# Tiles with one neighbour per node without a mix, even streams of gathers and counts, and powers for pairs of tiles

**Trace summary.** The page is one execution under the profiler, slowest core; times in us unless marked ns, Lnnn a source line. Parts: engine busy times, 40 slices in busy tenths (PEclk is TensorE's granted clock), DMA queues, the critical chain, the costliest instruction groups (busy, mean ns, idle before and its releaser), DMA issues. The chain is left out here.

```text
span 1758.3 us, 27231 instructions
## 1 busy us (share of the span) xinstructions
PE 1697.5 (97%) x8922; PEld 899.1 (51%) x8923; DVE 1431.5 (81%) x3288; ACT 1035.3 (59%) x1605; POOL 1344.6 (76%) x1511
## 2 busy tenths in 40 slices
PE   4999999999999999899999999999998999999996
PEld 2555555555555555455555554555554455555553
DVE  8999999878996666688888878887887888888873
ACT  3666666666666666555655656665565565656562
POOL 5777788778777776888878778877878778878861
PEclk8999999999999999999999999999999999999998
DMA  5455555555555554334444444444444444444440
GB/s 165 162 172 173 168 177 176 181 176 169 178 170 179 175 173 150 123 113 133 139 140 129 140 132 134 145 133 130 144 138 131 134 152 146 154 145 143 157 131 36
DMA packets 85396, 261.36 MB, mean 149 GB/s; under 512 B 20962, under 2 KB 20962, under 8 KB 85256
## 3 DMA queue, kind: packets, MB, share of 16 engines
q0 software_dynamic: 83440, 256.77, 45.4%
q1 hardware_dynamic: 1817, 2.86, 0.5%
HBM read 173.82 MB, written 102.60 MB: 157 GB/s over the span
## 5 line engine op out<-in xcount | busy, mean ns | idle before, releaser
L904 PE MATMUL bank<-weights,turned 128*128 128x512 f16 x3128 | 741.9, 380 | 2.7 <-ACT turned L396 2.7
L341 POOL DMA_INDIRECT out_dram<-result,ids x391 | 402.5, 1029 | 144.2 <-issue 96.0
L319 POOL DMA_INDIRECT rows<-in_x_dram,ids x391 | 419.3, 1072 | 100.2 <-issue 83.3
L904 PEld LDWEIGHTS bank<-weights,turned 128*128 128x128 f16 x3128 | 288.9, 98 | 391.7 <-ACT turned L396 73.2
L396 ACT ACTIVATE turned<-bank 128x512 f16<-128x512 f32 x391 | 233.3, 597 | 322.9 <-PE bank L928 321.4
L779 DVE TENSOR_TENSOR turned<-bank,turned 128x512 f16<-128x512 f32 x391 | 268.6, 687 | 142.4 <-ACT turned L396 141.7
L795 DVE SCALAR_TENSOR_TENSOR result<-bank,fold,bias 128x512 f32<-128x512 f32 x391 | 289.2, 740 | 96.9 <-PE bank L942 96.8
L410 ACT ACTIVATE h<-rows,norm 128x512 f32<-128x512 f32 x391 | 315.0, 806 | 65.1 <-DVE norm L844 56.0
L319 POOL DMA_INDIRECT rows<-in_x_dram,src_ids x259 | 268.8, 1038 | 79.2 <-issue 70.0
L938 PE MATMUL bank<-weights,mix_turned 128*128 128x512 f16 x1312 | 310.0, 379 | 1.2 <-ACT mix_turned L430 1.2
L430 ACT ACTIVATE mix_turned<-bank 128x512 f16<-128x512 f32 x164 | 97.8, 597 | 295.8 <-PE bank L914 295.8
(11 more groups left out here) (183 smaller groups left out, 1090.4 us busy)
## 6 DMA issues: line engine op xcount, KB each, us to landing
rows<-in_x_dram,ids POOLq DMA_INDIRECT x391, 3.5
out_dram<-result,ids POOLq DMA_INDIRECT x391
rows<-in_x_dram,src_ids POOLq DMA_INDIRECT x259, 3.5
raw_w<-in_L_gnn_W_r_dram SPq DMA_DIRECT2D x1, 1024.0 KB, 5.5
raw_w<-in_L_gnn_W_l_dram SPq DMA_DIRECT2D x1, 1024.0 KB, 7.7
dst_parts<-in_dst_dram SPq DMA_DIRECT2D x1, 293.0 KB, 3.3
bias<-in_L_gnn_b_l_dram SPq DMA_DIRECT2D x1, 256.0 KB, 7.9
zone_buffer<-zone_keys SPq DMA_DIRECT2D x2, 48.0 KB, 1.8
```

The costliest lines, as they stand in the source:

```text
L319: pool.indirect_dma_start(out=rows[:, row % RING, :], out_offset=None, in_=x[:, :], in_offset=bass.IndirectOffsetOnAxis(ap=index, axis=0), ...
L341: pool.indirect_dma_start(out=out[:, :], out_offset=bass.IndirectOffsetOnAxis(ap=ids[:, c:c + 1], axis=0), in_=result[:, (k - 2) % RESULTS ...
L904: pe.matmul(out_banks[k % 4][:, :], turned[:, k % 2, 0, f, :], weights[:, 0, part, f, :], start=False, stop=False, skip_group_check=True)
```

**Starting point.**

- time, median of 3 runs: 1760.3 us (1760.07 to 1760.87)
- profiled execution: 1759.8 us, span 1758.3 us
- mean granted TensorE clock: 0.991
- TensorE busy: 1697.5 us (97%)
- VectorE busy: 1431.5 us (81%)
- GpSimd busy: 1344.6 us (76%)
- ScalarE busy: 1035.3 us (59%)
- gathers and stores by GpSimd: 391 + 259 gathers, 391 stores, about 1.03 to 1.07 us each

**Reference program.**

```python
def _layernorm(x, axis=-1, eps=1e-05):
    m = jnp.mean(x, axis=axis, keepdims=True)
    v = jnp.var(x, axis=axis, keepdims=True)
    return (x - m) / jnp.sqrt(v + eps)

h = jnp.maximum(_layernorm(x, axis=-1), 0.0)
x_l = h @ W_l.T + b_l
agg = jax.ops.segment_sum(x_l[src], dst, num_segments=N_NODES)
deg = jax.ops.segment_sum(jnp.ones_like(src, dtype=x.dtype), dst, num_segments=N_NODES)
out = x + agg / jnp.maximum(deg, 1.0)[:, None] + h @ W_r.T
```

**Change tried.**

- Plan: the rows are one stream. The row up to which VectorE has counted, and GpSimd has gathered, is set for each step, and the stream is smoothed backwards so that one step takes at most a given number of rows. Powers and shifts go by groups of four alone tiles or two joined ones. The ring of gathered rows grows from 24 to 32.
- Tiles with one slot ("uniform"): a node without a neighbour gathers its own row a second time, so both shares are 1/2 for every node. VectorE makes no mix; TensorE transposes the neighbour's row as it stands, and the own row goes through a third weight set, W_r + W_l / 2. The second set becomes W_l / 2, and shares elsewhere are doubled.
- The third set: four VectorE operations add half of W_l to W_r, sixteen transposes by TensorE, four copies by ScalarE, four subtractions by VectorE, at four more steps among the alone tiles. The ring for normed neighbour rows takes over the memory of the raw weights.

```diff
-RING = 24
+RING = 32
 HS_RING = 8
 RESULTS = 4
-ALONE_AHEAD, JOINED_AHEAD = 11, 6
-ALONE_STATS, JOINED_STATS = 8, 4
-GROUP = 4
+FIRST_STEP = -11
+COUNTED_AHEAD, GATHERED_AHEAD = 5, 3
+GROUP, PAIR = 4, 2
...
+        ends = [1] + list(range(GROUP, self.alone, GROUP)) + list(range(self.alone, tiles, PAIR)) + [tiles]
+        self.groups = [(a, z) for a, z in zip([0] + ends, ends) if z > a]
+        self.counted = self.smoothed(
+            {k: max([0] + [self.row[z] for a, z in self.groups if a <= k + COUNTED_AHEAD])
+             for k in range(FIRST_STEP, tiles + 1)},
+            lambda k: 1 + (k >= 96 and k % 8 == 0) if k < self.alone else max(1, min(4, 5 - self.sums(k + 1))))
+        self.gathered = self.smoothed(
+            {k: self.counted[min(k + GATHERED_AHEAD, tiles)] for k in range(FIRST_STEP, tiles + 1)},
+            lambda k: 1 + (k >= 96 and k % 8 == 0) if k < self.alone else 4)
...
+    def smoothed(self, wanted, most):
+
+        done = dict(wanted)
+        for k in range(self.tiles, FIRST_STEP, -1):
+            done[k - 1] = max(done[k - 1], done[k] - most(k))
+        return done
+
+    def sums(self, k):
+        return self.slots[k] if self.is_joined(k) and self.slots[k] > 1 else 0
+
+    def rows_of(self, done, k):
+
+        return range(done.get(k - 1, 0), done[min(k, self.tiles)] if k >= FIRST_STEP else 0)
+
+    def groups_at(self, k):
+
+        return [(a, z) for a, z in self.groups if self.counted.get(k - 1, 0) < self.row[z] <= self.counted.get(k, 0)]
+
+    def tile_of(self, row):
+
+        k = max(t for t in range(self.tiles) if self.row[t] <= row)
+        return k, row - self.row[k]
+
+    def uniform(self, k):
+        return self.is_joined(k) and self.slots[k] == 1
...
-                u = k + JOINED_STATS - 1
-                span = (u, u + 1) if plan.is_joined(u) else None
-                first_row, n_rows = (plan.row[u], 1 + plan.slots[u]) if span else (0, 0)
-                u = k + ALONE_STATS - 1
-                if plan.is_alone(u) and plan.group(u):
-                    span = plan.group(u)
-                    first_row, n_rows = span[0], span[1] - span[0]
-                if span:
-                    r = slice(first_row, first_row + n_rows)
-                    pool.wait_ge(moments_done, span[1])
-                    pool.tensor_scalar(spread[:, k % 2, 0:n_rows], moments[:, r, 1], EPS, SCALE ** -2, ALU.add, ALU.mult)\
-                        .then_inc(spread_done, span[1] - span[0])
+                groups = plan.groups_at(k - 1)
+                for a, z in groups:
+                    r, n = slice(plan.row[a], plan.row[z]), plan.row[z] - plan.row[a]
+                    pool.wait_ge(moments_done, plan.row[z])
+                    if plan.groups.index((a, z)) >= 2:
+                        pool.wait_ge(rstd_done, plan.row[plan.groups[plan.groups.index((a, z)) - 2][1]])
+                    pool.tensor_scalar(spread[:, plan.groups.index((a, z)) % 2, 0:n], moments[:, r, 1], EPS, SCALE ** -2,
+                                       ALU.add, ALU.mult).then_inc(spread_done, n)
 
                 if plan.is_tile(k - 2):
                     pool.wait_ge(evicted, k - 1)
@@ -343,30 +369,28 @@
                         in_=result[:, (k - 2) % RESULTS, :], in_offset=None, bounds_check=last_row, oob_is_err=False)\
                         .then_inc(stored[(k - 2) % RESULTS], 16)
 
-                if span:
-                    pool.wait_ge(spread_done, span[1])
-                    pool.tensor_tensor(norm[:, r, 0], spread[:, k % 2, 0:n_rows], power[:, 0:n_rows], ALU.pow)\
-                        .then_inc(rstd_done, span[1] - span[0])
-
-                u = k + ALONE_AHEAD
-                if plan.is_alone(u):
-                    if u == 0:
+                for a, z in groups:
+                    r, n = slice(plan.row[a], plan.row[z]), plan.row[z] - plan.row[a]
+                    pool.wait_ge(spread_done, plan.row[z])
+                    pool.tensor_tensor(norm[:, r, 0], spread[:, plan.groups.index((a, z)) % 2, 0:n], power[:, 0:n],
+                                       ALU.pow).then_inc(rstd_done, n)
+
+                for row in plan.rows_of(plan.gathered, k):
+                    u, i = plan.tile_of(row)
+                    c = plan.column[u]
+                    if row == 0:
                         pool.wait_ge(ring_in, 16)
                     if u < ZONE_AT:
                         pool.wait_ge(ids_ready, u // 8 + 1)
                     elif u == ZONE_AT:
                         pool.wait_ge(zone_ready, 1)
-                    gather(plan.row[u], ids[:, u:u + 1])
-
-                u = k + JOINED_AHEAD
-                if plan.is_joined(u):
-                    if u == ALONE:
+                    elif row == plan.row[ALONE]:
                         pool.wait_ge(lists_done, 1)
-                    c = plan.column[u]
-                    gather(plan.row[u], ids[:, c:c + 1])
-                    for i in range(plan.slots[u]):
-                        place = c - ALONE if i == 0 else TILES - 1 - c
-                        gather(plan.row[u] + 1 + i, src_ids[i][:, place:place + 1])
+                    if i == 0:
+                        gather(row, ids[:, c:c + 1])
+                    else:
+                        place = c - ALONE if i == 1 else TILES - 1 - c
+                        gather(row, src_ids[i - 1][:, place:place + 1])
...
+                if u == ALONE:
+                    act.wait_ge(w_turned, 3 * FC)
                 if n >= HS_RING:
-                    act.wait_ge(added, n - HS_RING + 1)
+                    v = max(t for t in range(ALONE, TILES) if plan.hs[t] <= n - HS_RING)
+                    if plan.uniform(v):
+                        act.wait_ge(mix_turned_done, v - ALONE + 1)
+                    else:
+                        act.wait_ge(added, plan.adds[v] + n - HS_RING - plan.hs[v] + 1)
...
-                if k - 1 in WL_STEPS:
-                    f = WL_STEPS.index(k - 1)
-                    act.wait_ge(w_turned, FC + f + 1)
-                    act.activation(weights[:, 1, 0, f, :], mix_banks[f % 2][:, :], ACT.Copy, scale=wscale[:, :])\
-                        .then_inc(w_hi, 1)
+                if k - 1 in W_STEPS:
+                    n = W_STEPS.index(k - 1)
+                    act.wait_ge(w_turned, FC + n + 1)
+                    act.activation(weights[:, 1 + n // FC, 0, n % FC, :], mix_banks[n % 2][:, :], ACT.Copy,
+                                   scale=wscale[:, 1 - n // FC:2 - n // FC]).then_inc(w_hi, 1)
...
-                then(dve.tensor_scalar(own_share[:, :], share[:, :], -1.0, None, ALU.add))
+                then(dve.tensor_scalar(own_share[:, :], share[:, :], -1.0, 2.0, ALU.add, ALU.mult))
+                then(dve.tensor_scalar(share[:, :], share[:, :], 2.0, None, ALU.mult))
+                then(dve.scalar_tensor_tensor(lone_src[:, :], kind[:, 0:UNIFORM], float(REACH), ids[:, ALONE:ALONE + UNIFORM],
+                                              ALU.is_ge, ALU.mult))
+                then(dve.scalar_tensor_tensor(src_ids[0][:, 0:UNIFORM], kind[:, 0:UNIFORM], float(REACH),
+                                              src_ids[0][:, 0:UNIFORM], ALU.is_lt, ALU.mult))
+                yield
+                ready()
+                then(dve.tensor_tensor(src_ids[0][:, 0:UNIFORM], src_ids[0][:, 0:UNIFORM], lone_src[:, :], ALU.add))
...
-                u = k + ALONE_STATS
-                if not plan.is_alone(u):
-                    u = k + JOINED_STATS if plan.is_joined(k + JOINED_STATS) else None
-                if u is not None:
-                    first_row, n_rows = plan.row[u], 1 + plan.slots[u]
-                    dve.wait_ge(rows_in[first_row % RING], 16 * (first_row // RING + 1))
-                    dve.bn_stats(stats[:, u % 2, 0, :], rows[:, first_row % RING, :]).then_inc(stats_done, 1)
+                fresh = plan.rows_of(plan.counted, k)
+
+                def count(some):
+
+                    for row in some:
+                        dve.wait_ge(rows_in[row % RING], 16 * (row // RING + 1))
+                        dve.bn_stats(stats[:, k % 2, row - fresh[0], :], rows[:, row % RING, :]).then_inc(stats_done, 1)
+
+                count(fresh[0:1])
 
                 if plan.is_tile(k - 1):
                     e = k - 1
@@ -795,43 +836,30 @@
                     dve.scalar_tensor_tensor(result[:, e % RESULTS, :], out_banks[e % 4][:, :], fold[:, :], bias[:, :],
                                              ALU.mult, ALU.add).then_inc(evicted, 1)
 
+                for a, z in plan.groups_at(k - 2):
+                    r = slice(plan.row[a], plan.row[z])
+                    dve.wait_ge(rstd_done, plan.row[z])
+                    for t in range(a, z):
+                        if plan.sums(t):
+                            c, w = plan.column[t] - ALONE, slice(plan.row[t], plan.row[t + 1])
```

(158 more changed lines are left out.)

9 lines of the change are left out of this document (5 added, 4 removed).

**Outcome.** Faster: a run takes 0.71% less time than it did.

The changed kernel took 1748.0 us (median of 4 runs, 1747.3 to 1749.6) where the kernel before took 1760.6 us in the same comparison: 0.9929 of the time, 95% interval 0.9915 to 0.9944, so 12.6 us or 0.7% faster. The prediction was 1747 us.

What follows compares the result with a forecast made beforehand. The prediction took the matrix engine (TensorE) as the bound, with only its idle stretches to win: of 15.0 plus 3.6 us recoverable it expected 17, minus 3.9 us, leaving 13 us: 1747 us, range 1738 to 1757.

Steps and rivals of the forecast that it cites:

- the wait: From 700 to 1690 us: 15.0 us of TensorE idle for VectorE's mix_turned, the longest traced to GpSimd's norm behind gathers.
- 3.6 us for the granted clock: In a later stretch with a many-neighbour tile: granted clock falls to 0.94, worth about another 3.6 us.
- the cure in the joined stage: Joined tiles: spreading gathers and counting evenly takes away the mix_turned idle time, part of 17 us expected.
- The pairs of powers: Joined stage: powers for pairs halve GpSimd's small operations, giving slack off the path, with no time counted.
- the stage boundary as a gain: Where alone tiles end and joined ones begin, TensorE busy 53.03 of 60 us: even spreading removes the burst of gathers.
- the sum: Whole kernel: 15.0 plus 3.6 us recoverable, 17 expected, minus 3.9 us, leaving 13 us and 1747 us.
- the third weight set: Early: sixteen weight transposes cost 2.4 us; eight more wide VectorE operations, about 6 us, charged as 1.5 us.
- the missing mix is slack: Uniform tiles: each saves VectorE a 0.74 us mix, giving slack off the path.
- The gain: 17 us expected of 15.0 plus 3.6 us, since tiles with five to seven neighbours still overload VectorE and ScalarE.
- the cost: Early, added on the path: 2.4 us of weight transposes and 1.5 us for a crowded VectorE, 3.9 us.

**Why the time came out near the forecast, though two of its steps were wrong.**

**The main cause.** The kernel went from 1760.6 to 1748.0 us because TensorE nearly stopped waiting behind VectorE in the joined stage (13.1 us of waits for `mix_turned` from 790 to 1690 us became 0.3 us). The largest part in that has the new order of VectorE's step together with the longer lead, which no headline of the change names. To ask for a power is to wait for GpSimd's result. VectorE now asks for the powers of joined tiles one step later than GpSimd starts them, as it always did for alone tiles, near the front of its step in place of the end; and it turns the low half of `mix_turned`, which TensorE needs, ahead of most counts and sums. In the profiles VectorE's waits for GpSimd's norm from 790 to 1690 us fell from 16.1 us to 4.9 us, TensorE's busy time there rose from 886.20 to 898.23 of 900 us, and the joined stage from tile 234 on took 16.0 us less. VectorE's lines of that wait, before and after:

```profile
DVE norm L833 <- POOL norm L348: 16.1, 14, 4.5
```

```profile
DVE norm L845 <- POOL norm L375: 4.9, 3, 2.9
```

With the pairs of powers and the even streams taken away and the mixes of one-slot tiles back, so that the new order, the longer lead and the larger ring are what is left in the joined stage, that stage still kept 8.9 of the 16.0 us (8.7 us with those mixes still missing; lead and ring were not parted). From there, with the old places and the question a step earlier again, the joined stage lost 17.9 us (the kernel went from 1758.0 to 1788.0 us). With only the question a step earlier, now at the front of the step, it lost 65.3 us, and the kernel went from 1758.0 to 1841.0 us. These 83 us are no measure of what the change won: the kernel before asked as early, but at the end of its step. The later question needs the longer lead: with the lead and ring of before and the new order the kernel took 1868.3 us. The longer lead with the old order was no gain (9.0 us more than the kernel before in the joined stage; why it was worse is not settled). Of the rest of the 16 us, pairs of powers hold 4.2 and evenness 3.1 us, by taking them away one after the other.

How much of the 8.9 us is the later question and how much the new place of the low half is not settled, as no run has the one without the other in the way that the kernel before had it. The place counts: in the kernel before, VectorE's 16.1 us of waits for norms went with 13.1 us of waits by TensorE; in the changed kernel with powers for single tiles VectorE still waited 11.2 us, and TensorE only 2.4 us. First TensorE's line of the kernel before, then both lines of that run:

```profile
PE bank L942 <- DVE mix_turned L839: 13.1, 14, 4.6
```

```profile
DVE norm L845 <- POOL norm L375: 11.2, 6, 4.6
```

```profile
PE bank L983 <- DVE mix_turned L867: 2.4, 1, 2.4
```

**Right: the wait.** The prediction named TensorE's 15.0 us of waits for mix_turned from 700 to 1690 us and put the longest down to VectorE's wait for GpSimd's norm. Those 15.0 us are 0.3 us now. It added 3.6 us for the granted clock around 1360 us. That term is too large: twelve wide matmuls took 1.89 and 3.25 us there in place of 1.04 and 1.89 us, so about 2.2 us. The rest of the 3.6 us is, by estimate, low clock during the wait itself, which stands in the 15.0 us already.

**Wrong: the cure in the joined stage.** The prediction gave all of that gain to gathers and counts spread evenly. Evenness holds 3.1 us of the stage's 16.0 us; the new order was in the diff (`groups_at(k - 2)` on VectorE beside `groups_at(k - 1)` on GpSimd) and was not read. The pairs of powers were called slack off the path: in the joined stage they hold 4.2 us, and 2.6 us of that go for the rows that they need farther ahead, so by the time they are worth 1.2 us, with overlapping intervals.

**Wrong: the stage boundary as a gain.** The prediction counted the boundary's burst as taken away. From tile 222 to 234 the changed kernel did win 8.6 us, but between tiles 150 and 222 it lost 7.8 us, a loss that the sum had no term for. Both have one source: with the rows taken ahead moved into the last steps of the alone stage, the loss went to 0.0 and the gain to 0.4 us, and the kernel took 1750.0 us against 1748.0 us. The burst was moved, not removed, because GpSimd had no free time in that stage. VectorE's extra counts are not what made the loss: from 540 to 720 us it was busy 118.4 of 180 us, and it stood 36.5 us before GpSimd's norm there, 1.1 us with the rows taken late. GpSimd's rows from 300 to 540 us in the kernel before (busy us, mean ns | idle before):

```profile
L319 POOL DMA_INDIRECT rows<-in_x_dram,ids x80 | 84.3, 1054 | 22.2 <-issue 21.9 <-DVE moments L826 0.3
L341 POOL DMA_INDIRECT out_dram<-result,ids x80 | 82.0, 1025 | 24.4 <-issue 18.4 <-POOL spread L335 6.0
L348 POOL TENSOR_TENSOR norm<-spread,power 128x4 f32<-128x4 f32 x20 | 20.9, 1045 | 0.6
L335 POOL TENSOR_SCALAR spread<-moments 128x4 f32<-128x4 f32 x20 | 5.2, 262 | 1.6 <-DVE moments L826 0.2
```

Busy 192.4 us and idle 48.8 us fill the 240 us. Of the idle time 40.3 us is "issue", a gap ahead of an instruction in which it waited for nothing that the profile shows, and 6.0 us is the gap between GpSimd's own spread and the store behind it; 0.5 us is put down to VectorE. So it is 3.0 us of GpSimd for each tile, and TensorE takes 3.0 us for one. The page of the kernel before shows GpSimd as 76% busy, and this is why its busy share misled. What one extra gather then does, in the changed kernel's timeline:

```profile
682.98 1.00 POOL L349 DMA_INDIRECT rows<-in_x_dram,src_ids  x1 [0.31 <-ACT bank L447]
...
684.53 1.05 POOL L367 DMA_INDIRECT out_dram<-result,ids  x1 [0.28 <-POOL spread L361]
...
685.61 1.05 POOL L375 TENSOR_TENSOR norm<-spread,power 128x4 f32<-128x4 f32 x1
...
686.77 0.16 DVE L849 SCALAR_TENSOR_TENSOR norm<-moments,norm 128x4 f32<-128x4 f32 x1 [3.43 <-POOL norm L375]
...
686.94 0.66 DVE L818 TENSOR_TENSOR turned<-bank,turned 128x512 f16<-128x512 f32 x1
...
687.66 1.04 PE L989 MATMUL bank<-weights,turned 128*128 128x512 f16 x4 [0.88 <-DVE turned L818]
```

A neighbour's row ahead of its time, then the store, then the power; VectorE stands 3.43 us before it, turns its low half late, and TensorE idles 0.88 us. "DMA: Bandwidth & Descriptors" of the Trainium skill (SWDGE vs HWDGE vs iDMA) says that descriptors of DMAs issued from GpSimd are made by software on GpSimd itself; the trace agrees, as each gather keeps GpSimd busy for about 1.05 us.

**Right in size: the third weight set.** The prediction charged 2.4 us of transposes and 1.5 us of stalls behind a full VectorE, 3.9 us; from tile 6 to 24 it cost 3.8 us, and with the set left away (and the mixes back) that stretch cost nothing and the kernel took 1746.8 us. TensorE idled 1.8 us from 60 to 120 us; the stretch from 180 to 240 us, where VectorE is full and the prediction looked for the stall, stayed as it was (59.92 us busy before, 59.90 us after).

**Right: the missing mix is slack.** With the mixes of one-slot tiles back the kernel took 1749.3 us, 1.3 us more, within the intervals. By the stretches up to the last tile the third set costs slightly more than it brings (-12.3 us against the kernel before without it, -11.8 us with it); by the times (1746.8 against 1748.0 us, overlapping intervals) that is likely and not shown.

**Why the sum fitted.** The gain was set at 17 us against 24.6 us won from the boundary on, and the cost at 3.9 us against 11.6 us in the alone stage and 1.0 us ahead of it: 13 us expected, 12 us in the profiles. The gain was too small by 7.6 us, mainly at the stage boundary, because only the waits for mix_turned were counted: of the 7.0 us that TensorE idled from 720 to 780 us they are 1.9 us, and 8.6 us were won. The cost was too small by about as much, because GpSimd was taken for an engine with room. One moved burst of gathers stands in both, 8.6 us won and 7.8 us lost, and nearly cancels. The joined stage's 16.0 us fit the forecast gain of 17 us because the wait was read rightly; that the change took it away mainly by an order of steps that the prediction had not read is luck.

**What to carry to other kernels.**

An engine's busy share can hide that it is full, when each instruction brings a gap of its own: add the "issue" idle time before calling an engine free, and do it in the stage from which work is to be borrowed. Work that a full engine does ahead of time is paid for where it is put; spread it only into a stage where that engine waits for others. And when a fast engine stands before a slow one's result, first look at how many steps after the start of that result the fast one asks for it, and where in its step the question stands. Here the later question in its new place, with a longer lead, kept 8.9 us of the joined stage's gain, and evening out the slow one's load 3.1 us.

**What the runs showed of the hardware.**

A long wait of TensorE can cost more than its length. After the 4.55 us that it waited at 1360 us in the kernel before, the next four wide matmuls took 1.89 us in place of 1.04 us and the eight behind them 3.25 us in place of 1.89 us, and the granted clock from 1320 to 1380 us was 0.94; in the changed kernel, without such a wait, it is 1.00 there:

```profile
1360.12 1.89 PE L942 MATMUL bank<-weights,mix_turned 128*128 128x512 f16 x4 [4.55 <-DVE mix_turned L839]
...
1361.80 3.25 PE L904 MATMUL bank<-weights,turned 128*128 128x512 f16 x8
...
1366.63 1.89 PE L938 MATMUL bank<-weights,mix_turned 128*128 128x512 f16 x8
...
1369.02 1.04 PE L942 MATMUL bank<-weights,mix_turned 128*128 128x512 f16 x4 [0.50 <-DVE mix_turned L839]
```

The longer time is that of the lower of the clock's two levels, 1.2 and 2.4 GHz; after the wait of 0.50 us the matmuls ran at the higher one. The changed kernel with the alone stage's extra rows late shows it again: after a wait of 4.78 us at 730 us four wide matmuls took 1.89 us, and the granted clock from 720 to 780 us was 0.94.
